# Row maxima of two key chunks taken with one VectorE operation in an attention kernel

## The chip, the cores and the metric

The kernel runs on one core of a Trainium2 chip. The metric is the device time of one execution in microseconds (us). Times of several executions are given as a median with the lowest and highest; the profile is of one more execution.

## What is computed

The reference is one transformer block with modulated layer norms: attention, then a soft mixture of experts. Only the attention concerns the change.

```python
h = _layernorm(x, axis=-1) * (1 + ca) + sa            # x: 2 x 2048 x 512
q = (h @ Wq + bq).reshape(b, t, 16, 32)               # 16 query heads of 32
k = (h @ Wk + bk).reshape(b, t, 4, 32)                # 4 key heads, each for 4 query heads
v = (h @ Wv + bv).reshape(b, t, 4, 32)
q, k = rope(q), rope(k)
attn = einsum('bikgd,bjkd->bkgij', qg, k) * 32 ** -0.5
attn = where(causal, attn, finfo(dt).min)
p = softmax(attn.astype(float32), axis=-1).astype(dt)
x = x + ga * (einsum('bkgij,bjkd->bikgd', p, v).reshape(b, t, 512) @ Wo)
...
```

The softmax is taken with the true maximum of each row of scores subtracted.

## The kernel before

Each of the two batches runs through four phases: the first layer norm with the weights' scaling, then projections and attention, then the output projection with the second layer norm, then the mixture. Queries, keys and values are kept as a high and a low 16-bit half. `q_stack` and `k_stack` hold, for one head, 96 rows: three stripes of 32, so that one product of 96 rows gives the scores with the low halves in; a 97th row holds the negated row maximum for the queries and ones for the keys.

**Projection stage.** `PROJ` lists 22 chunks, first the four key chunks of 512 tokens, then four query chunks, two of values and the other queries. For each chunk PE multiplies (L1537), VectorE adds bias and rotates into a slot of `turned`, a ring of three (L1155, L1156), POOL adds the two parts (L627), ScalarE writes the high half (L789), POOL the low half (L644), SP stores both into a scratch in HBM and loads them back as stripes (`stack_chunk`). From chunk 10 on, PE also makes the scores for the row maxima of heads 0 and 1 (L1220 on VectorE).

**Attention loop** (`attend`, one on each engine). Its 320 steps are 16 heads of 20 units. A unit is two key tiles by up to 512 queries, in two banks of PSUM. At step u PE makes the scores of unit u + 2 (`scores`, L1588), then the products for row maxima listed for the step (`score_rows`, L1546, the causal mask added by a product with the identity, L1549), then the value products of unit u - 2 (`values`, L1610). ScalarE takes the exponential of a unit (L819), which waits for the value products four units back. The low half of the exponentials, `p_lo`, is made on POOL (L667) or on VectorE (L1186), as the list `ON_POOL` says: in the first 14 heads VectorE has units 2, 5, 8, 12, 15 and 18 of the 20. The value products of a unit wait for its low half.

**Row maxima.** During head n the maxima of head n + 2 are made, so this work is in 14 heads of 16. For each tile i of 128 queries and each chunk p of 512 keys that it sees (`MAX_UNITS`, 40 in a head), PE writes one bank of up to 512 scores and VectorE reduces it to a column of `row_max` (`take_maximum`, L1164). The three banks 5, 6, 7 are a ring in the order of `maxima_ring`, two units in a step: an item waits until the item three before it has been read (`ring_free`). The ring also serves the turning of a head's maxima into a row (`maxima_row`: VectorE L1170, PE L1555, ScalarE L796) and, at every fourth head, four quarters of finished outputs (`turn`: VectorE L1205 and L1208, PE L1562, ScalarE L801). POOL divides a finished head by its sums (`normalise`, L652 and L655).

Every engine works off its own list in order, and waits on semaphores.

Of the kernel before, what the change touches and what calls it, by code (L numbers as in the profile page):

```python
# [15 lines left out]
BF16 = mybir.dt.bfloat16  # L16
# [53 lines left out]
LAST = [max(k for k, u in enumerate(UNITS) if u[0] == j) for j in range(4)]  # L70
MAX_UNITS = [(i, p) for i in range(NT) for p in range(i // 4 + 1)]
NA = len(MAX_UNITS)

AHEAD = 2
UT = H * NU
ON_POOL = [(u % 10 not in (2, 5, 8) if u < (H - AHEAD) * NU else u % 5 in (1, 3)) for u in range(UT)]
POOL_BEFORE = [sum(ON_POOL[:u]) for u in range(UT + 1)]

# [30 lines left out]

NM = (H - AHEAD) * NA  # L110
ROW_STEP = 1
SPLIT_STEPS = [9, 10]
# [5 lines left out]
def maxima_ring():  # L118

    at, items = [[] for _ in range(UT)], []  # L120
    for u in range(UT):
        n, k = divmod(u, NU)
        if n + AHEAD < H:
            at[u] += [("unit", n * NA + m) for m in range(k * NA // NU, (k + 1) * NA // NU)]
        if k == ROW_STEP and n + AHEAD - 1 < H:
            at[u].append(("row", n + AHEAD - 1))
        if n and n % G == 0 and k in TURN_STEPS:
            at[u].append(("turn", (n // G - 1) * 4 + TURN_STEPS.index(k)))
        items += at[u]
    bank = {item: MAX_BANKS[v % 3] for v, item in enumerate(items)}  # L130
    held = {item: items[v - 3] if v >= 3 else None for v, item in enumerate(items)}
    return at, bank, held
# [30 lines left out]
def program(nc, x, wq, bq, wk, bk, wv, bv, wo, gamma, beta, mu, scale, w1, b1, w2, b2, cond, wmod, cos_tab, sin_tab, out):  # L163
    mu_dram = nc.dram_tensor("mu_scratch", [P, E, 2 * KT * S], FP16, kind="Internal").ap()
    l_dram = nc.dram_tensor("logits_scratch", [E, S, T], F32, kind="Internal").ap()
    qk_dram = nc.dram_tensor("qk_scratch", [HKV + 1, 2, P, T], FP16, kind="Internal").ap()
    x1_dram = nc.dram_tensor("x1_scratch", [B, T, D], F32, kind="Internal").ap()
    keep = ExitStack()
    with keep:
# [3 lines left out]
        def sem(name):  # L173
# [8 lines left out]
        mask_qk = sb("mask_qk", [P, P], BF16)  # L182
        mask_kq = sb("mask_kq", [P, P], BF16)
        onesf = sb("onesf", [P, P], F32)
        ones_col = sb("ones_col", [P, 1], FP16)
# [68 lines left out]
        sin = sb("sin", [P, T], F32, ctx)  # L254
        neg_max = sb("neg_max", [P, NT], FP16, ctx)
        max_t = sb("max_t", [NT, P], FP16, ctx)
        o_rec = sb("o_rec", [P, 2, NT], F32, ctx)
# [9 lines left out]

        p_hi = p32[:, :, :].bitcast(BF16)[:, :, 1:4 * BANK:2]
        ctx.close()

# [66 lines left out]
        pj_ps, pj_sb, pj_sum, pj_hi, pj_lo = (  # L337
            sem(n) for n in ("pj_ps", "pj_sb", "pj_sum", "pj_hi", "pj_lo"))
        first_ps, first_max = sem("first_ps"), sem("first_max")
        a_ps, a_max, c_dve, c_ps, c_act, c_row = (sem(n) for n in ("a_ps", "a_max", "c_dve", "c_ps", "c_act", "c_row"))  # L340
# [62 lines left out]
        def _(sp):  # L403
# [30 lines left out]
            with sp.Fori(0, B) as b:  # L434
# [145 lines left out]
        def _(pool):  # L580
# [38 lines left out]
            with pool.Fori(0, B) as b:  # L619
# [9 lines left out]
                def low_halves(n):  # L629
# [43 lines left out]
                for n in range(NPJ):  # L673
                    add_turned(n + 1)
                    low_halves(n)
                attend()
# [57 lines left out]
        def _(act):  # L734
# [26 lines left out]
            with act.Fori(0, B) as b:  # L761
# [13 lines left out]
                def high_halves(n):  # L775
# [9 lines left out]
                    else:  # L785
# [3 lines left out]
                        act.activation(halves[:, m % 4, 0, :], t[:, 0:512], ACT.Copy).then_inc(pj_hi, 1)  # L789

                def maxima_row(r, bank):

                    act.wait_ge(c_ps, b * H + r + 1)
                    if r:
                        act.wait_ge(c_row, (b * H + r) * 16)
                    act.activation(max_t[:, :], ps[0:NT, bank, 0:P // 2].bitcast(FP16), ACT.Copy).then_inc(c_act, 1)  # L796
# [14 lines left out]
                def attend():  # L811
                    for u in range(UT):
# [7 lines left out]
                        for kind, i in (ITEMS_AT[u - 1] if u else []):  # L820
                            if kind == "row":
                                maxima_row(i, RING_BANK[kind, i])
                            elif kind == "turn":
                                outputs_quarter(i // 4, i % 4, RING_BANK[kind, i])
                    evacuate(H - 1, 3)

                for n in range(NPJ):
                    high_halves(n)
                    if n == N_FIRST - 1:
# [162 lines left out]
        def _(dve):  # L992
# [106 lines left out]
            with dve.Fori(0, B) as b:  # L1099
# [59 lines left out]
                def take_maximum(w):  # L1159

                    i, p = MAX_UNITS[w % NA]
                    cols = min((i + 1) * P - p * BANK, BANK)
                    dve.wait_ge(a_ps, b * NM + w + 1)
                    dve.reduce_max(row_max[:, (w // NA + AHEAD) % 2, i, p:p + 1], ps[:, RING_BANK["unit", w], 0:cols], AX.X).then_inc(a_max, 1)  # L1164

# [292 lines left out]
        def _(pe):  # L1458
# [46 lines left out]
            with pe.Fori(0, B) as b:  # L1505
# [36 lines left out]
                def score_rows(g, h, i, p, bank):  # L1542
# [7 lines left out]
                    return mm  # L1550

                def maxima_row(r, bank):

                    pe.wait_ge(c_dve, b * H + r + 1)
                    pe.transpose(ps[0:NT, bank, 0:P // 2].bitcast(FP16), neg_max[:, :], identh[:, :]).then_inc(c_ps, 1)  # L1555
# [9 lines left out]
                def ring_free(item):  # L1565

                    held = RING_HELD[item]
                    if held and held[0] == "unit":
                        pe.wait_ge(a_max, b * NM + held[1] + 1)
                    elif held and held[0] == "row":  # L1570
                        pe.wait_ge(c_act, b * H + held[1] + 1)
# [44 lines left out]
                def attend():  # L1616

                    pe.wait_ge(first_max, (b + 1) * (AHEAD * NF) + 2)
                    pe.wait_ge(pj_sb, (b + 1) * NPJ)
                    scores(0)  # L1620
                    scores(1)
                    for u in range(UT + LAG):
                        if u + 2 < UT:
                            scores(u + 2)
                        for kind, i in (ITEMS_AT[u] if u < UT else []):
                            if kind == "unit":
# [3 lines left out]
                                ring_free((kind, i))  # L1630
                                score_rows(n // G, n % G, *MAX_UNITS[i % NA], RING_BANK[kind, i]).then_inc(a_ps, 1)
                        if u >= LAG:
# [215 lines left out]
```

## Time and profile before

| | us |
|---|---|
| median of 3 executions | 3041.05 (3038.01 to 3042.16) |
| the profiled execution | 3040.56 |
| its span, first to last instruction | 3038.8 |
| busy in the span: PE / VectorE / POOL / ScalarE | 2490.4 / 1868.3 / 1337.5 / 1276.4 |

The engines are named PE (TensorE's products), PEld (its weight loads), DVE (VectorE), ACT (ScalarE), POOL (GpSimd) and SP (the queue that issues the loads and stores). Busy times are of one execution; the ends of PE's products are modelled, so its busy time is not its time at full rate. L1164 is line 1164 of the kernel before. In a row of instructions stand line, engine, operation, output and input, shapes and count; then busy time in us and mean duration in ns of one; then idle time before them and who ended it. An `x` with a number is a count.

### The profile page before, as it was taken

How to read it: one execution, taken by the hardware profiler on the slowest of the kernel's cores; microseconds unless marked ns; L12 is line 12 of the kernel's file. 1: busy time of each engine (PE TensorE's matmuls, PEld its weight loads, DVE VectorE, ACT ScalarE, POOL GpSimd, SP SyncE). 2: the span in 40 equal slices, each digit the busy share in tenths (PEclk: the TensorE clock that was granted, in tenths of full speed). 3: DMA queues.
4: the chain of work that ended last, by engine and by line, in shares of the span. 5: the costliest groups of instructions: out<-in, count | busy, mean ns of one | idle time of the engine just before them, and what ended most of it. 6: DMA issues, size and time to landing. Idle time of an engine off the chain costs nothing.

```text
span 3038.8 us, 57990 instructions
## 1 busy us (share of the span) xinstructions
PE 2490.4 (82%) x20992; PEld 1421.2 (47%) x21016; DVE 1868.3 (61%) x2802; ACT 1276.4 (42%) x1834; POOL 1337.5 (44%) x880
## 2 busy tenths in 40 slices
PE   6478888888717999999966898888873699999998
PEld 4444555555403444445433355555551344444544
DVE  3558999899684323333536799899968533333364
ACT  1132556566434344443212265665552534444421
POOL 0035888887651000004732488878866100000374
PEclk9579999999867999999987999999986699999999
DMA  4222000000101121223432210000001012221343
GB/s 178 102 75 91 13 18 13 7 2 2 39 28 46 70 73 53 72 69 101 151 121 88 71 40 13 18 7 2 2 11 56 32 63 72 71 73 63 92 133 116
DMA packets 110845, 178.32 MB, mean 59 GB/s; under 512 B 15813, under 2 KB 61894, under 8 KB 108774
## 3 DMA queue, kind: packets, MB, share of 16 engines
q1 hardware_dynamic: 110278, 170.38, 17.0%
q8 instruction: 178, 2.92, 0.4%
q10 hardware_dynamic: 288, 4.19, 0.3%
q14 instruction: 101, 0.83, 0.1%
HBM read 109.39 MB, written 65.01 MB: 57 GB/s over the span
## 4 chain that ended last, share of the span: by engine, by line
PE 47%; POOL 24%; issue 16%; DVE 7%; ACT 3%; DMA 1%; DVEq 1%; POOLq 0%; SPq 0%; ACTq 0%
POOL p_lo L667 19%; PE ps L1704 11%; PE ps L1727 11%; PE ps L1768 4%; PE ps L1771 4%; PE ps L1769 4%; PE ps L1717 2%; PE ps L1537 1%; PE ps L1745 1%; PE ps L1677 1%; POOL xf L690 1%; PE ps L1474 1%; PE ps L1546 1%; POOL cos L652 1%; PE ps L1751 1%
## 5 line engine op out<-in xcount | busy, mean ns | idle before, releaser
L667 POOL TENSOR_TENSOR p_lo<-p 128x1024 f16<-128x1024 f32 (+2 forms) x424 | 777.1, 1855 | 172.8 <-ACT p L819 171.3
L819 ACT ACTIVATE p<-ps 128x1024 f32<-128x1024 f32 (+2 forms) x640 | 569.8, 895 | 334.1 <-PE ps L1610 330.6
L1164 DVE TENSOR_REDUCE row_max<-ps 128x1 f32<-128x512 f32 (+2 forms) x1120 | 610.5, 601 | 76.0 <-PE ps L1549 44.6
L727 POOL TENSOR_TENSOR o_th<-o_th,token_max 128x512 f32<-128x512 f32 x128 | 190.3, 1512 | 985.2 <-ACT token_max L964 891.4
L1546 PE MATMUL ps<-k_stack,q_stack 96*128 96x512 f16 (+3 forms) x1280 | 391.9, 358 | 88.4 <-DVE row_max L1164 68.0
L1610 PE MATMUL ps<-v_stack,p 128*128 128x65 f16 x4352 | 365.4, 197 | 48.1 <-POOL p_lo L667 46.9
L1588 PE MATMUL ps<-q_stack,k_stack 97*128 97x512 f16 (+3 forms) x1280 | 373.2, 362 | 35.6 <-ACT p L819 30.3
L1610 PEld LDWEIGHTS ps<-v_stack,p 128*128 128x128 bf16 x4352 | 316.4, 100 | 106.0 <-POOL p_lo L667 65.0
L1610 PE MATMUL ps<-v_stack,p_lo 128*128 128x65 f16 x4352 | 363.9, 197 | 0.0
L1704 PE MATMUL ps<-xn_th,mu_ring 128*128 128x512 f16 x1024 | 327.2, 387 | 11.8 <-ACT o_th L914 7.6
L1186 DVE TENSOR_TENSOR p_lo<-p 128x1024 f16<-128x1024 f32 (+1 forms) x216 | 314.2, 1459 | 29.5 <-ACT p L819 29.5
L1354 DVE TENSOR_REDUCE half_max<-l_st 128x1 f32<-128x1024 f32 x64 | 78.1, 1220 | 397.9 <-ACT l_st L909 397.9
L1727 PE MATMUL ps<-xln_h,o_tl 128*128 128x512 f16 x1024 | 320.2, 379 | 0.0
L1610 PEld LDWEIGHTS ps<-v_stack,p_lo 128*128 128x128 f16 x4352 | 302.8, 100 | 21.5 <-issue 3.9
L1546 PEld LDWEIGHTS ps<-k_stack,q_stack 96*128 96x128 f16 x1280 | 121.6, 99 | 268.2 <-DVE row_max L1164 152.9
L1424 DVE TENSOR_TENSOR o_tl<-o_th 128x512 f16<-128x512 f32 x128 | 162.0, 1278 | 94.2 <-ACT o_th L944 84.2
L1704 PE MATMUL ps<-xn_tl,mu_ring 128*128 128x512 f16 x512 | 198.1, 387 | 0.0
L1769 PE MATMUL ps<-so_l,o_th 128*128 128x512 f16 x512 | 194.1, 379 | 0.0
L1727 PE MATMUL ps<-xln_l,o_tl 128*128 128x512 f16 x512 | 194.0, 379 | 0.0
L1768 PE MATMUL ps<-so_h,o_th 128*128 128x512 f16 x512 | 193.7, 378 | 0.0
L1373 DVE TENSOR_TENSOR o_tl<-ps,o_tl 128x512 f16<-128x512 f32 x128 | 85.2, 686 | 176.2 <-ACT o_tl L919 176.2
L1771 PE MATMUL ps<-so_h,o_tl 128*128 128x512 f16 x512 | 193.3, 378 | 0.0
(234 smaller groups left out, 4060.3 us busy)
## 6 DMA issues: line engine op xcount, KB each, us to landing
logits_scratch<-l_st SPq DMA_DIRECT2D x64, 512.0 KB, 4.2
o_th<-logits_scratch SPq DMA_DIRECT2D x128, 256.0 KB, 3.0
w_sb<-in_L_ffn_W_dram SPq DMA_DIRECT2D x64, 256.0 KB, 2.8
q_stack<-qk_scratch SPq DMA_DIRECT2D x96, 128.0 KB, 2.9
qk_scratch<-o_tl SPq DMA_DIRECT2D x40, 256.0 KB, 2.2
mu_ring<-mu_scratch SPq DMA_DIRECT2D x32, 256.0 KB, 5.0
x_scratch<-xf SPq DMA_DIRECT2D x32, 256.0 KB, 2.0
xn_th<-x_scratch SPq DMA_DIRECT2D x8, 1024.0 KB, 8.4
```

The source lines that it names most:

```text
L667: pool.tensor_tensor(p_lo[:, u % 4, 0:w], p32[:, u % 4, 0:w], p_hi[:, u % 4, 0:w], ALU.subtract).then_inc(lo_pool, 1)
L819: act.activation(p32[:, u % 4, 0:w], scores_of(u, w), ACT.Exp, scale=SM_SCALE).then_inc(exp_done, 1)
L1164: dve.reduce_max(row_max[:, (w // NA + AHEAD) % 2, i, p:p + 1], ps[:, RING_BANK["unit", w], 0:cols], AX.X).then_inc(a_max, 1)
L1186: dve.tensor_tensor(p_lo[:, u % 4, 0:w], p32[:, u % 4, 0:w], p_hi[:, u % 4, 0:w], ALU.subtract).then_inc(lo_dve, 1)
L1546: mm = pe.matmul(ps[:, bank, 0:w], q_stack[0:SROWS, g % 2, h, i * P:(i + 1) * P], k_stack[0:SROWS, g, p * BANK:p * BANK + w], start=True, ...
L1588: mm = pe.matmul(ps[:, bank, col:col + QC - q0], k_stack[:, g, kt * P:(kt + 1) * P], q_stack[:, g % 2, h, j * QC + q0:(j + 1) * QC], start ...
L1610: mm = pe.matmul(ps[:, 4, qt * VW:(qt + 1) * VW], part[:, u % 4, at:at + P], v_stack[:, g, kt, :], start=(kt == 0 and qt == 0 and part is ...
L1704: mm = pe.matmul(ps[:, q, :], mu_ring[:, t % 3, left, k, :], right[:, k, q * BANK:(q + 1) * BANK], start=(m == 0), stop=(m == 3 * KT - 1))
L1727: mm = pe.matmul(ps[:, 6, :], num_t[:, r, left, a, :], (xln_h, xln_l)[right][:, a, :], start=(a == 0 and left == right), stop=(a == NT - 1 ...
L1768: pe.matmul(ps[:, t % NB, :], c_hi[:, r, at], so_h[:, e, :], start=(e == 0), stop=False)
L1769: pe.matmul(ps[:, t % NB, :], c_hi[:, r, at], so_l[:, e, :], start=False, stop=False)
L1771: pe.matmul(ps[:, t % NB, :], c_lo[:, r, at], so_h[:, e, :], start=False, stop=(e == E - 1))
```

## The change

The larger of two numbers is one of them plus the positive part of the difference. For two neighbouring key chunks A and B, the scores against B - A are made by a product with the keys' difference; ScalarE takes their positive part (Relu, `gain_of`, after the exponential of the next step's unit) into a 16-bit SBUF tile `gain`; the scores against A are made as before in a bank; one VectorE operation adds the bank and `gain` and takes the row maximum of the sum. In a head 12 pairs are so formed, and 16 chunks stay single, in place of 40 chunks. The differences of the keys, in two halves, are made in the projection stage (`difference` and `low_difference` on POOL, `high_difference` on ScalarE), stored to scratch and loaded back as stripes ahead of the residual's load. A pair's difference item comes one step before its unit in the order of the ring, and has a bank of its own. Steps are dealt by a cost of columns instead of by count. VectorE's units of low halves in the first 14 heads become 1, 4, 7, 10, 13, 16 and 19.

```diff
-MAX_UNITS = [(i, p) for i in range(NT) for p in range(i // 4 + 1)]
+def max_units():
+    units = []
+    for i in range(NT):
+        paired = [p for p in (0, 2) if p + 1 <= i // 4 and (p + 1 < i // 4 or i % 4 >= 2)]
+        for p in range(i // 4 + 1):
+            if p in paired:
+                units.append((i, p, True))
+            elif p - 1 not in paired:
+                units.append((i, p, False))
+    return units
...
+MAX_COST = [BANK if pair else min((i + 1) * P - p * BANK, BANK) + P // 2 for i, p, pair in MAX_UNITS]
+MAX_STEP = [sum(MAX_COST[:m]) * NU // sum(MAX_COST) for m in range(NA)]
...
-ON_POOL = [(u % 10 not in (2, 5, 8) if u < (H - AHEAD) * NU else u % 5 in (1, 3)) for u in range(UT)]
+ON_POOL = [(u % 20 not in (1, 4, 7, 10, 13, 16, 19) if u < (H - AHEAD) * NU else u % 5 in (1, 3)) for u in range(UT)]
...
-            at[u] += [("unit", n * NA + m) for m in range(k * NA // NU, (k + 1) * NA // NU)]
+            at[u] += [("diff", n * NQ + PAIRS_BEFORE[m]) for m in range(NA) if MAX_STEP[m] == k + 1 and MAX_UNITS[m][2]]
+            at[u] += [("unit", n * NA + m) for m in range(NA) if MAX_STEP[m] == k]
...
+                    if blk == KB and c % 2:
+                        sp.wait_ge(kd_lo, b * 2 + c // 2 + 1)
+                        settle(sp)
+                        load(kd_dram[c // 2].rearrange("a p t -> p a t"), d_halves[:, c // 2], st_kd)
...
                 stack_chunk(*before)
+                sp.wait_ge(st_kd, (b + 1) * 32)
+                settle(sp)
+                sp.wait_ge(pj_sb, (b + 1) * NPJ)
+                settle(sp)
+                for pair in range(2):
+                    for row, part in enumerate((0, 0, 1)):
+                        src = kd_dram[pair, part].rearrange("(h p) t -> p h t", p=DH)
+                        load(d_stack[pair][0][row * DH:(row + 1) * DH], src[:, 0:3], ld_kd)
+                        load(d_stack[pair][1][row * DH:(row + 1) * DH], src[:, 3:4], ld_kd)
                 load(x_st, x[b].rearrange("(t p) d -> p t d", p=P), ld_xr)
...
+                def difference(r):
+                    t0, t1 = (turned[:, T_SLOT[2 * r + a]] for a in range(2))
+                    pool.wait_ge(pj_sum, b * NCK + 2 * r + 2)
+                    pool.tensor_tensor(t1[:, 512:1024], t1[:, 0:512], t0[:, 0:512], ALU.subtract).then_inc(kd_sum, 1)
+                def low_difference(r):
+                    pool.wait_ge(kd_hi, b * 2 + r + 1)
+                    pool.tensor_tensor(d_halves[:, r, 1, :], turned[:, T_SLOT[2 * r + 1]][:, 512:1024], d_halves[:, r, 0, :],
+                                       ALU.subtract).then_inc(kd_lo, 1)
...
+                def high_difference(r):
+                    act.wait_ge(kd_sum, b * 2 + r + 1)
+                    act.activation(d_halves[:, r, 0, :], turned[:, T_SLOT[2 * r + 1]][:, 512:1024], ACT.Copy).then_inc(kd_hi, 1)
+                def gain_of(d, bank):
+                    act.wait_ge(a_diff, b * NDIFF + d + 1)
+                    if d >= 3:
+                        act.wait_ge(a_max, b * NM + pair_unit(d - 3) + 1)
+                    act.activation(gain[:, d % 3, :], ps[:, bank, :], ACT.Relu).then_inc(a_gain, 1)
...
                     dve.wait_ge(a_ps, b * NM + w + 1)
+                    if pair:
+                        d = w // NA * NQ + PAIRS_BEFORE[w % NA]
+                        dve.wait_ge(a_gain, b * NDIFF + d + 1)
+                        settle(dve)
+                        dve.tensor_tensor_reduce(gain[:, d % 3, :], ps[:, RING_BANK["unit", w], :], gain[:, d % 3, :], 1.0, -3e38, ALU.add, ALU.max,
+                                                 row_max[:, (w // NA + AHEAD) % 2, i, p:p + 1]).then_inc(a_max, 1)
+                        return
...
+                def score_gains(g, h, i, p, bank):
+                    three, one = d_stack[p // 2]
+                    keys = three[:, g] if g < 3 else one[:, 0]
+                    diagonal = p + 1 == i // 4
+                    mm = pe.matmul(ps[:, bank, :], q_stack[0:SROWS, g % 2, h, i * P:(i + 1) * P], keys, start=True, stop=not diagonal)
+                    if diagonal:
+                        for a in range(i % 4, 4):
+                            mm = pe.matmul(ps[:, bank, a * P:(a + 1) * P], identb[:, :], (mask_qk if a == i % 4 else mask_all)[:, :],
+                                           start=False, stop=(a == 3))
+                    return mm
...
+                    elif held and held[0] == "diff":
+                        pe.wait_ge(a_gain, b * NDIFF + held[1] + 1)
...
+                            elif kind == "diff":
+                                n = i // NQ + AHEAD
+                                if i == 0:
+                                    pe.wait_ge(ld_kd, (b + 1) * (12 * 16))
+                                ring_free((kind, i))
+                                score_gains(n // G, n % G, *MAX_UNITS[pair_unit(i) % NA][0:2], RING_BANK[kind, i]).then_inc(a_diff, 1)
```

## Rows read from the trace of the kernel before

**Rows 1.** Busy us by stage: from:to, length, engines with instruction counts, clock, DMA

```profile
290.00:710.00 420.00, 364.92 (x4932) 236.76 (x4930) 390.76 (x614) 248.97 (x326) 356.35 (x203) 0.96 0.05 15
...
1745.00:2165.00 420.00, 364.14 (x4918) 235.91 (x4918) 388.94 (x611) 250.64 (x328) 356.69 (x204) 0.96 0.05 16
```

**Rows 2.** The negated maxima's instructions, 620 to 810 us: durations, first and last start

```profile
L1170 DVE TENSOR_REDUCE neg_max<-row_max x5: 220/220/220, 620.3 to 754.0; 128x16 f16<-128x64 f32 x5
```

**Rows 3.** Busy us, 320 to 720 us: PE, PEld, DVE, ACT, POOL

```profile
320.00:720.00 400.00, 346.93 (x4690) 225.43 (x4687) 369.76 (x581) 237.83 (x311) 335.71 (x191) 0.96 0.03 9
```

**Rows 4.** Waits, 320 to 720 us: waiting <- waited for: us, times, longest

```profile
ACT p L819 <- PE ps L1610: 130.4, 164, 2.8
PEld ps L1546 <- DVE row_max L1164: 66.8, 96, 2.5
...
PEld ps L1610 <- POOL p_lo L667: 21.1, 24, 1.1
...
PEld ps L1588 <- ACT p L819: 10.4, 29, 0.7
```

**Rows 5.** The chain of waits, 320 to 720 us, shares by line

```profile
by line: POOL p_lo L667 59.3%; issue 31.0%; POOL cos L652 2.4%; POOL sin L652 2.3%; DVE row_max L1164 1.4%; PE ps L1610 0.8%; PE ps L1588 0.6%; POOLq L666 0.6%; PE ps L1546 0.6%; ACT p L819 0.4%; DVE p_lo L1186 0.2%; POOL o_sb L655 0.2%; PO
```

**Rows 6.** Groups of instructions by form, 320 to 720 us

```profile
L1164 DVE TENSOR_REDUCE row_max<-ps 128x1 f32<-128x512 f32 x335 | 216.2, 680 | 14.2 <-PE ps L1546 12.6
L667 POOL TENSOR_TENSOR p_lo<-p 128x1024 f16<-128x1024 f32 x96 | 201.8, 2119 | 58.5 <-ACT p L819 58.5
...
L1186 DVE TENSOR_TENSOR p_lo<-p 128x1024 f16<-128x1024 f32 x48 | 77.4, 1613 | 0.0
L667 POOL TENSOR_TENSOR p_lo<-p 128x896 f16<-128x896 f32 x36 | 63.4, 1760 | 0.9 <-ACT p L819 0.3
...
L667 POOL TENSOR_TENSOR p_lo<-p 128x384 f16<-128x384 f32 x35 | 42.6, 1217 | 3.0 <-ACT p L819 2.9
...
L1164 DVE TENSOR_REDUCE row_max<-ps 128x1 f32<-128x384 f32 x48 | 26.5, 552 | 14.5 <-PE ps L1549 14.5
...
L1164 DVE TENSOR_REDUCE row_max<-ps 128x1 f32<-128x256 f32 x48 | 19.8, 413 | 0.0
...
L1186 DVE TENSOR_TENSOR p_lo<-p 128x896 f16<-128x896 f32 x12 | 15.9, 1321 | 0.0
...
L1164 DVE TENSOR_REDUCE row_max<-ps 128x1 f32<-128x128 f32 x48 | 13.4, 280 | 0.0
...
L1186 DVE TENSOR_TENSOR p_lo<-p 128x384 f16<-128x384 f32 x12 | 9.5, 790 | 0.0
```

**Rows 7.** Nearest durations, of the whole execution and of 320 to 720 us

```profile
L1373 DVE TENSOR_TENSOR o_tl<-ps,o_tl 128x512 f16<-128x512 f32 x128 | 85.2, 686 | 176.2 <-ACT o_tl L919 176.2
L919 ACT ACTIVATE o_tl<-ps 128x512 f16<-128x512 f32 x128 | 72.9, 596 | 140.8 <-PE ps L1717 140.8
L819 ACT ACT_TABLE_LOAD x2 | 2.6, 1283 | 0.0
...
L819 ACT ACTIVATE p<-ps 128x384 f32<-128x384 f32 x48 | 23.5, 489 | 38.4 <-PE ps L1610 38.4
...
L1174 DVE RECIPROCAL o_rec<-cos 128x16 f32<-128x16 f32 x6 | 1.5, 245 | 0.0
```

**Rows 8.** Durations of two POOL lines: ns minimum/median/maximum, first and last start

```profile
L644 POOL TENSOR_TENSOR o_tl<-o_th,o_tl x40: 1151/1155/1163, 186.3 to 1744.4; 128x512 f16<-128x512 f32 x40
...
L667 POOL TENSOR_TENSOR p_lo<-p x424: 817/1888/2882, 288.6 to 2261.5; 128x1024 f16<-128x1024 f32 x81, 128x384 f16<-128x384 f32 x32, 128x896 f16<-128x896 f32 x29
```

**Rows 9.** Instructions in order of time: start, us; and the issues of one load

```profile
194.97 1.36 SPq L405 DMA_DIRECT2D k_stack<-qk_scratch  x3
...
290.22 0.39 SPq L405 DMA_DIRECT2D xn_tl<-in_L_attn_x_dram  x1
...
296.16 0.54 PE L1546 MATMUL ps<-k_stack,q_stack 96*128 96x512 f16 x2
...
q_stack<-qk_scratch SPq DMA_DIRECT2D x96, 128.0 KB, 2.9
```

More of the change, by code:

```diff
@@ L70 @@
 LAST = [max(k for k, u in enumerate(UNITS) if u[0] == j) for j in range(4)]
-MAX_UNITS = [(i, p) for i in range(NT) for p in range(i // 4 + 1)]
+def max_units():
[8 more added lines that the diff above has]
+    return units
+MAX_UNITS = max_units()
 NA = len(MAX_UNITS)
+MAX_COST = [BANK if pair else min((i + 1) * P - p * BANK, BANK) + P // 2 for i, p, pair in MAX_UNITS]
+PAIRS_BEFORE = [sum(pair for _, _, pair in MAX_UNITS[:m]) for m in range(NA + 1)]
+NQ = PAIRS_BEFORE[NA]
+MAX_STEP = [sum(MAX_COST[:m]) * NU // sum(MAX_COST) for m in range(NA)]
 AHEAD = 2
 UT = H * NU
-ON_POOL = [(u % 10 not in (2, 5, 8) if u < (H - AHEAD) * NU else u % 5 in (1, 3)) for u in range(UT)]
+ON_POOL = [(u % 20 not in (1, 4, 7, 10, 13, 16, 19) if u < (H - AHEAD) * NU else u % 5 in (1, 3)) for u in range(UT)]
 POOL_BEFORE = [sum(ON_POOL[:u]) for u in range(UT + 1)]
@@ L110, with pair_unit @@
 NM = (H - AHEAD) * NA
+NDIFF = (H - AHEAD) * NQ
+PAIR_UNITS = [m for m in range(NA) if MAX_UNITS[m][2]]
+def pair_unit(d):
+    return d // NQ * NA + PAIR_UNITS[d % NQ]
 ROW_STEP = 1
@@ L166, in program @@
     qk_dram = nc.dram_tensor("qk_scratch", [HKV + 1, 2, P, T], FP16, kind="Internal").ap()
+    kd_dram = nc.dram_tensor("kd_scratch", [2, 2, P, BANK], FP16, kind="Internal").ap()
     x1_dram = nc.dram_tensor("x1_scratch", [B, T, D], F32, kind="Internal").ap()
@@ L183, in program @@
         mask_kq = sb("mask_kq", [P, P], BF16)
+        mask_all = sb("mask_all", [P, P], BF16)
         onesf = sb("onesf", [P, P], F32)
@@ L255, in program @@
         neg_max = sb("neg_max", [P, NT], FP16, ctx)
+        gain = sb("gain", [P, 3, BANK], FP16, ctx)
         max_t = sb("max_t", [NT, P], FP16, ctx)
@@ L268, in program @@
         p_hi = p32[:, :, :].bitcast(BF16)[:, :, 1:4 * BANK:2]
+        w_h_rest = w_h[:, 0:2, :].rearrange("p k n -> p (k n)")[0:SROWS, T:T + BANK]
+        w_l_rest = w_l[:, :, :].rearrange("p k n -> p (k n)")[0:SROWS, 2 * T:2 * T + 3 * BANK]
+        x_t_rest = x_t[:, :, :].rearrange("p k t -> p (k t)").bitcast(FP16)[0:SROWS, 0:BANK]
+        sin_rest = sin.bitcast(FP16)[0:SROWS, 0:3 * BANK]
+        d_stack = [(three.rearrange("p (h t) -> p h t", h=3), one.rearrange("p (h t) -> p h t", h=1))
+                   for three, one in ((w_l_rest, w_h_rest), (sin_rest, x_t_rest))]
+        d_halves = o_tl[:, 0, :].rearrange("p (r a n) -> p r a n", r=2, a=2)
         ctx.close()
@@ L338, in program @@
             sem(n) for n in ("pj_ps", "pj_sb", "pj_sum", "pj_hi", "pj_lo"))
+        kd_sum, kd_hi, kd_lo, st_kd, ld_kd, a_diff, a_gain = (sem(n) for n in ("kd_sum", "kd_hi", "kd_lo", "st_kd", "ld_kd", "a_diff", "a_gain"))
         first_ps, first_max = sem("first_ps"), sem("first_max")
@@ L609, in _ @@
             pool.tensor_copy(pick_b2[:, :], pick_f[:, :]).then_inc(consts, 1)
+            pool.memset(mask_all[:, :], NEG).then_inc(consts, 1)
             pool.sem_inc(o_done, 2)
@@ L674, in _ @@
                     add_turned(n + 1)
+                    if n in (0, 2):
+                        difference(n // 2)
+                    elif n in (1, 3):
+                        low_difference(n // 2)
                     low_halves(n)
@@ L824, in attend @@
                                 outputs_quarter(i // 4, i % 4, RING_BANK[kind, i])
+                            elif kind == "diff":
+                                gain_of(i, RING_BANK[kind, i])
                     evacuate(H - 1, 3)
                 for n in range(NPJ):
+                    if n in (1, 3):
+                        high_difference(n // 2)
                     high_halves(n)
@@ L1159, in take_maximum @@
                 def take_maximum(w):
-                    i, p = MAX_UNITS[w % NA]
+                    i, p, pair = MAX_UNITS[w % NA]
                     cols = min((i + 1) * P - p * BANK, BANK)
                     dve.wait_ge(a_ps, b * NM + w + 1)
+                    if pair:
[5 more added lines that the diff above has]
+                        return
                     dve.reduce_max(row_max[:, (w // NA + AHEAD) % 2, i, p:p + 1], ps[:, RING_BANK["unit", w], 0:cols], AX.X).then_inc(a_max, 1)
@@ L1616, in attend @@
                 def attend():
+                    pe.wait_ge(consts, 18)
                     pe.wait_ge(first_max, (b + 1) * (AHEAD * NF) + 2)
@@ L1630, in attend @@
                                 ring_free((kind, i))
-                                score_rows(n // G, n % G, *MAX_UNITS[i % NA], RING_BANK[kind, i]).then_inc(a_ps, 1)
+                                score_rows(n // G, n % G, *MAX_UNITS[i % NA][0:2], RING_BANK[kind, i]).then_inc(a_ps, 1)
+                            elif kind == "diff":
+                                n = i // NQ + AHEAD
[3 more added lines that the diff above has]
+                                score_gains(n // G, n % G, *MAX_UNITS[pair_unit(i) % NA][0:2], RING_BANK[kind, i]).then_inc(a_diff, 1)
                         if u >= LAG:
```

## The prediction

> **What bounds the kernel now.** I began with the table by stage [rows 1]: in each batch the same 420 us stretch holds the attention loop of the 14 heads that also take maxima for a later head, and there VectorE is busy 93% (390.76 of 420), POOL 85%, PE 87% and ScalarE 59%; the second batch repeats the first within 0.5%. The change works almost only in these two stretches. The row maxima are turned once per head, so their negation marks the heads: five of them from 620.3 to 754.0 us [rows 2] make (754.0 - 620.3) / 4 = 33.4 us a head. The window from 320 to 720 us holds 12 heads, so its busy times over 12 are the loads of one head [rows 3]: VectorE 30.8, PE 28.9, POOL 28.0, ScalarE 19.8 us. A head takes 2.6 us more than its most loaded engine.
>
> Then who waits for whom [rows 4]: PE waits for VectorE's maxima 66.8 us, for POOL 21.1 and for ScalarE 10.4, together 98.3 us or 8.2 a head. PE's true need is therefore nearer 33.4 - 8.2 = 25.2 us than the modelled 28.9. The reader is to see that PE stands longest before score banks that VectorE has not read yet. The chain of waits tells it differently [rows 5]: of this stretch it gives 59.3% to POOL's low halves and 1.4% to the maxima. Both engines are close to full, and which of them paces is the open point; the load says VectorE, the chain says POOL.
>
> **The change part by part, for one head.** *Maxima.* From the loop bounds, 40 reductions per head become 16, with 12 pair operations and 12 ScalarE positive parts beside them; 12 pairs replace 24 reductions. By form [rows 6] the old ones cost (216.2 + 26.5 + 19.8 + 13.4) / 12 = 23.0 us. The 16 left are six of 512 columns (0.645 each, 216.2 / 335), two of 384 (0.552), four of 256 (0.413) and four of 128 (0.280): 7.7 us. Removed: 15.3. (Neighbours of these rows overlap by some tenths of a us; I leave that out.)
>
> *The pair operation* (add a bank and a 16-bit SBUF tile, write 16 bits, maximum beside it) has no row of its own. Nearest is the addition of a bank and a 16-bit tile over 512 columns, 0.686 us [rows 7]. Below, it can hardly cost less than the plain 512-column reduction, 0.645. Above, if the maximum is written by a second small instruction, the 16-element reciprocal is the nearest row, 0.245, together 0.93. I take 0.686: 12 of them 8.2 us, with ends 7.7 and 11.2.
>
> *Low halves moved from POOL to VectorE.* VectorE had units of 1024 (four), 896 and 384 columns in a head and gets three, two and two; POOL had eight, three and three and keeps nine, two and two. By form VectorE goes from (77.4 + 15.9 + 9.5) / 12 = 8.6 to 3 x 1.613 + 2 x 1.321 + 2 x 0.790 = 9.1, plus 0.5. POOL goes from 8 x 2.119 + 3 x 1.760 + 3 x 1.217 = 25.9 to 9 x 2.119 + 2 x 1.760 + 2 x 1.217 = 25.0, minus 0.9.
>
> So VectorE needs 30.8 - 15.3 + 8.2 + 0.5 = 24.2 us a head (27.2 at the upper price), and POOL 28.0 - 0.9 = 27.1.
>
> *ScalarE.* A 512-column bank copied to 16 bits takes 0.596 us [rows 7]; below, the 384-column exponential takes 0.489, and the new operation is wider. I take 0.596: 12 x 0.596 = 7.2, ScalarE 19.8 + 7.2 = 27.0. It runs in line between two exponentials. What covers it: ScalarE waits for PE's value products 130.4 us in 164 waits, 0.80 us each [rows 4], and the difference scores come ahead of those products in PE's order, so the positive part falls into that wait. Without the cover each costs its 0.596. Since ScalarE and POOL are then equally full and work one after the other on the same units, I charge a fifth, 0.12 us for each, 1.4 us a head. That is a choice between 0 and 7.2; twice my value, 2.8, is the upper end of the forecast's own range, and the full price is a rival.
>
> A rule against this part: the Trainium skill, ScalarE: Activation LUTs, section Rules for kernel authors, says to do a relu on VectorE and not on ScalarE. By that rule VectorE would get twelve more operations, by the row for a bank (0.686) 8.2 us, 32.4 in all and above the 30.8 it has now; no run here shows it, and the row decides for ScalarE.
>
> *PE.* A pair takes two products of 512 columns where it took two of up to 512. Only in the pairs that end with i = 6 and i = 14 is the second 128 columns wider and has one more 128-column masking product, in a head four such small pieces, hidden in PE's 8.2 us of waits. There are still 40 ring items a head on three banks, so no bank is asked for more often; 12 of the holders are now ScalarE instead of VectorE, and the pair operation waits for both.
>
> *Key differences in the projection stage.* Four POOL operations of 1.155 us [rows 8] and two ScalarE ones per batch. They sit in the first four chunks, whose slots are a ring of three, so that a late one has two chunks to catch up; SP issues two more stores, each after a wait that is over by then. I charge 1 us per batch, bounds 0 and 4 x 1.155 = 4.6.
>
> *Loading the differences.* SP now issues 12 loads ahead of the residual's load, which went at 290.22 us [rows 9]. Three loads of key chunks take 1.36 to issue, 0.45 each, so the twelfth goes at 290.22 + 11 x 0.45 = 295.2; a load from that scratch lands 2.9 us after its issue, so 298.1. PE reaches the first difference item where it now starts the maxima of step 4, 296.16: it waits 2 us per batch. Behind them in SP's queue stand the residual's load, not needed in this stage, and head 1's maxima row, needed 18 steps later.
>
> **The sum.** The most loaded engine falls from 30.8 to 27.1 us (POOL, ScalarE 27.0). A head is 27.1 + 2.6 + 1.4 = 31.1, so 2.3 saved; over 14 heads and 2 batches 64.4. Less 2 x 2 and 2 x 1: 58. The profiled execution took 3040.56 us (span 3038.8), 0.5 under the median 3041.05: 3040.6 - 58 = 2983. With 0 in place of 1.4: 3.7 x 28 - 6 = 98, so 2943. With 2.8: 0.9 x 28 - 6 = 19, so 3022.
>
> **The rivals.**
> A, POOL already paces: the chain's 59.3% [rows 5] speaks for it, PE's 66.8 us against 21.1 [rows 4] against it. Then a head follows POOL's load: 33.4 x 27.1 / 28.0 = 32.3, 1.1 x 28 - 6 = 25 saved, 3016.
>
> B, slower: the positive part holds up the next exponential, and through it the low half and the values. At full price, 7.2 us a head against the 66.8 / 12 = 5.6 us of waits removed: 1.6 x 28 + 6 = 51, 3092. It decides from 5.6 / 12 = 0.46 us per positive part. ScalarE's 0.80 us waits speak against it; for it, that ScalarE would then be as full as POOL.
>
> C, the pair operation streams twice, 2 x 0.686 = 1.37: VectorE 30.8 - 15.3 + 0.5 + 16.4 = 32.4, 1.6 x 28 + 6 = 51, again 3092. It decides from 1.23 us. No row speaks for it, none excludes it.
>
> D, the pair operation slows POOL as VectorE's low halves do. POOL's 1024-column form has a mean of 2.119 against a median of 1.888 [rows 6, 8]: 8 x 0.23 = 1.85 us a head beside 8.6 us of VectorE low halves, 0.22 per us. Then 8.2 x 0.22 = 1.8 more, POOL 28.9, a head 33.4 x 28.9 / 28.0 = 34.5, 1.1 x 28 + 6 = 37, 3078. Against it: POOL's subtraction in the projection stage stays at 1151 to 1163 ns in 40 [rows 8] while VectorE adds banks and tables there.
>
> E, the positive part needs another function table: 2 x 336 loads of 1.283 us [rows 7] make 862, 3903. Two loads at the exponential's line for 640 exponentials, with plain copies among them, show it for copies only. The Trainium skill, ScalarE: Activation LUTs, section Table sets, puts relu in every set; by it E does not come, and no run before shows it.
>
> **How the numbers follow.** Forecast 0.58 (2943 to 3022); A 0.17; still faster than 2943 0.05; B 0.09; C 0.04; D 0.03; E 0.01; within 0.2% (6 us, what a measurement here can tell) 0.03. Faster 0.58 + 0.17 + 0.05 = 0.80, same 0.03, slower 0.17. The range for 8 in 10 takes in A and some of both neighbours: 2930 to 3036.
>
> **What would show it.** The pair row near 0.69 us and VectorE near 24 of some 31 us a head; PE's waits for VectorE well under 66.8 us in 12 heads; the new ScalarE row near 0.60 with no third table load; POOL's share above 85%; one PE wait of about 2 us for the loaded differences per batch. Wrong if PE's waits move to ScalarE one for one (B), or if POOL's operations lengthen (D).

## The result and the profile after

The changed kernel takes 3026.77 us (median of 6), the kernel before 3041.23 beside it: ratio 0.9952, 95% interval 0.9939 to 0.9966. One of the six executions of the kernel before took 12563.51 us; the ratio leaves it out. The change is faster, by 14.5 us and not by the 58 forecast: outside the forecast's own range of 2943 to 3022, inside the wider one of 2930 to 3036. The profiled execution has a span of 3022.7 us.

Two tables of busy time of the changed kernel: first by stage, as [rows 1], then 320 to 720 us, as [rows 3] (from:to, length, PE, PEld, VectorE, ScalarE, POOL, clock, DMA).

```profile
290.00:710.00 420.00, 369.13 (x5015) 243.88 (x5014) 327.46 (x631) 327.14 (x484) 354.44 (x191) 0.97 0.06 17
...
1740.00:2160.00 420.00, 368.93 (x5081) 244.45 (x5079) 326.67 (x634) 330.64 (x489) 356.67 (x192) 0.98 0.06 17
...
320.00:720.00 400.00, 351.60 (x4854) 234.09 (x4853) 312.83 (x611) 314.24 (x466) 339.78 (x184) 0.97 0.04 10
```

VectorE fell from 93% to 78% of the stage, ScalarE rose from 59% to 78%; POOL stayed at 84 to 85%, where the prediction wanted it above 85%. The negated maxima mark the heads; first the changed kernel's, then 14 of the kernel before.

```profile
L1260 DVE TENSOR_REDUCE neg_max<-row_max x14: 219/220/221, 324.4 to 747.7; 128x16 f16<-128x64 f32 x14
```

```profile
L1170 DVE TENSOR_REDUCE neg_max<-row_max x14: 219/220/221, 321.0 to 754.0; 128x16 f16<-128x64 f32 x14
```

Over 13 intervals a head takes (747.7 - 324.4) / 13 = 32.6 us, against (754.0 - 321.0) / 13 = 33.3 before; the first mark comes 3.4 us later. So 9.7 us are saved over these intervals of the first batch, and 3.4 of them are lost ahead of the first mark. A window of 400 us now holds 400 / 32.6 = 12.3 heads, so the loads of a head are VectorE 25.5, ScalarE 25.6, POOL 27.7 us. Waits and chain of the same window, as [rows 4] and [rows 5]:

```profile
ACT p L898 <- PE ps L1714: 56.0, 61, 1.7
...
PEld ps L1636 <- DVE row_max L1254: 39.0, 38, 3.5
...
PEld ps L1692 <- ACT p L898: 20.8, 75, 0.4
PEld ps L1714 <- POOL p_lo L731: 14.8, 11, 1.4
...
by line: POOL p_lo L731 60.7%; issue 34.9%; POOL cos L716 1.9%; POOL sin L716 1.9%; POOLq L730 0.6%; POOL o_sb L719 0.2%; POOL w_l L719 0.1%
```

PE waits for VectorE less often, 38 times in place of 96, but longer, up to 3.5 us. The maxima have left the chain; POOL's low halves have not. By form, as [rows 6] and [rows 7]:

```profile
L731 POOL TENSOR_TENSOR p_lo<-p 128x1024 f16<-128x1024 f32 x110 | 231.9, 2124 | 51.1 <-ACT p L898 51.1
...
L1251 DVE CUSTOM_DVE_ANT_0 gain<-ps,gain 128x512 f16<-128x512 f32 x148 | 100.6, 686 | 57.0 <-PE ps L1636 53.8 <-issue 1.6 <-ACT gain L868 0.5
L868 ACT ACTIVATE gain<-ps 128x512 f16<-128x512 f32 x146 | 86.3, 600 | 6.5 <-PE ps L1650 4.2 <-PE ps L1647 1.8 <-DVE row_max L1251 0.3
...
L1276 DVE TENSOR_TENSOR p_lo<-p 128x1024 f16<-128x1024 f32 x36 | 54.6, 1516 | 0.0
...
L1276 DVE TENSOR_TENSOR p_lo<-p 128x896 f16<-128x896 f32 x24 | 45.9, 1913 | 0.0
L731 POOL TENSOR_TENSOR p_lo<-p 128x896 f16<-128x896 f32 x26 | 43.6, 1678 | 8.5 <-ACT p L898 8.5
L731 POOL TENSOR_TENSOR p_lo<-p 128x384 f16<-128x384 f32 x24 | 40.5, 1688 | 0.0
...
L1251 DVE DVE_READ_ACCUMULATOR2_ANT row_max<- 128x1 f32 x148 | 12.1, 82 | 0.0
```

The prices of the new operations are right. POOL's 384-column form is not: 1.688 us in place of 1.217, as the new list puts it beside VectorE's 896-column form, itself 1.913 in place of 1.321. (The last section shows what such a meeting does.)

### The profile page after: what moved, and what is told of

The parts are those of the page before. It is cut to its first block, busy times and chain, and to the rows that moved or that the text cites. A ratio compares the mean times of both kernels' runs of the same rounds, so it can differ in the third digit from the quotient of the medians.

```text
span 3022.7 us, 59505 instructions
## 1 busy us (share of the span) xinstructions
PE 2484.3 (82%) x21048; PEld 1427.9 (47%) x21072; DVE 1718.4 (57%) x2830; ACT 1440.3 (48%) x2174; POOL 1338.0 (44%) x861
## 4 chain that ended last, share of the span: by engine, by line
PE 47%; POOL 24%; issue 16%; DVE 6%; ACT 3%; DMA 2%; DVEq 1%; POOLq 0%; SPq 0%; ACTq 0%
POOL p_lo L731 19%; PE ps L1815 11%; PE ps L1838 11%; PE ps L1879 4%; PE ps L1882 4%; PE ps L1880 4%; PE ps L1828 2%; PE ps L1627 1%; PE ps L1856 1%; PE ps L1788 1%; POOL xf L758 1%; PE ps L1564 1%; PE ps L1862 1%; DVE row_max L1310 1%; PE ps L1636 1%
## 5 line engine op out<-in xcount | busy, mean ns | idle before, releaser
L1276 DVE TENSOR_TENSOR p_lo<-p 128x1024 f16<-128x1024 f32 (+2 forms) x244 | 341.8, 1405 | 32.0 <-ACT p L898 32.0
L1636 PE MATMUL ps<-k_stack,q_stack 96*128 96x512 f16 (+3 forms) x944 | 296.0, 346 | 69.8 <-DVE row_max L1254 47.8
L1251 DVE CUSTOM_DVE_ANT_0 gain<-ps,gain 128x512 f16<-128x512 f32 x336 | 228.4, 686 | 130.8 <-PE ps L1636 124.0
L1254 DVE TENSOR_REDUCE row_max<-ps 128x1 f32<-128x128 f32 x448 | 216.4, 501 | 77.8 <-PE ps L1636 45.1
L868 ACT ACTIVATE gain<-ps 128x512 f16<-128x512 f32 x336 | 198.7, 600 | 17.7 <-PE ps L1650 13.3
```

What stands on the lines that cost most here:

```text
L1251: dve.tensor_tensor_reduce(gain[:, d % 3, :], ps[:, RING_BANK["unit", w], :], gain[:, d % 3, :], 1.0, -3e38, ALU.add, ALU.max, row_max[:, ...
L1276: dve.tensor_tensor(p_lo[:, u % 4, 0:w], p32[:, u % 4, 0:w], p_hi[:, u % 4, 0:w], ALU.subtract).then_inc(lo_dve, 1)
L1636: mm = pe.matmul(ps[:, bank, 0:w], q_stack[0:SROWS, g % 2, h, i * P:(i + 1) * P], k_stack[0:SROWS, g, p * BANK:p * BANK + w], start=True, ...
```

## The experiments

Theories: P, POOL's low halves pace the loop; S, ScalarE's positive parts in line took the gain; V, VectorE's ring of score banks still paces. The others are told where they are tested. Ratios are to the kernel before, run beside each; its medians were 3037.5 to 3041.2 us, so that times of different experiments compare to some 4 us.

**One more low half off POOL.**

```diff
-ON_POOL = [(u % 20 not in (1, 4, 7, 10, 13, 16, 19) if ...
+ON_POOL = [(u % 20 not in (1, 3, 6, 8, 11, 13, 16, 18) if ...
```

> The changed kernel with eight low halves a head on VectorE (units 1, 3, 6, 8, 11, 13, 16, 18) in place of seven; nothing else differs. Theory P (POOL's low halves pace the attention loop, before and after): POOL has 28.1 us a head in the changed kernel and loses 1152 columns, about 2.3 us; at the same ratio of head to POOL load a head is 30.3 in place of 33.0, some 2950, and at least 40 us below the changed kernel, so at most 2985. Theory S (ScalarE's positive parts in line took the gain): 3015 to 3035, as POOL is not what is waited for. Theory V (VectorE's ring of score banks still paces): slower than the changed kernel, 3035 to 3060, as VectorE gets some 1.7 us a head more.

2996.26 us, ratio 0.9866 (0.9849 to 0.9882): 30 us under the changed kernel (26 by the ratios), though VectorE got more work. The time lies in none of the three ranges: faster than V and S allow, and slower than P's 2985.

**Narrow positive parts.**

```diff
-                    act.activation(gain[:, d % 3, :], ps[:, bank, :], ACT.Relu)...
+                    w = BANK if d < 3 else P
+                    act.activation(gain[:, d % 3, 0:w], ps[:, bank, 0:w], ACT.Relu)...
...
-                        act.activation(... ACT.Exp, scale=SM_SCALE)...
+                        act.activation(... ACT.Exp, scale=SM_SCALE / 64)...
```

> The changed kernel with the positive part taken over 128 columns in place of 512, from the fourth one on, so 0.27 us in place of 0.60, and the exponential's scale divided by 64; row maxima and weights are then others. Theory P: within 10 us of the changed kernel, 3017 to 3037. Theory S: 12 x 0.33 = 4 us a head less on the path, at least half of it seen: 2915 to 2975. Theory V: as P.

3024.96 us, ratio 0.9955 (0.9939 to 0.9972), as the changed kernel. In its window ScalarE spends half as much on them:

```profile
L869 ACT ACTIVATE gain<-ps 128x128 f16<-128x128 f32 x147 | 40.5, 276 | 5.8 <-PE ps L1651 4.2 <-PE ps L1648 0.9 <-DVE row_max L1252 0.3
```

S falls: 86.3 - 40.5 = 46 us less ScalarE time in 400 buy nothing. What the positive parts cost by being there at all is not shown by this.

**VectorE relieved in the kernel before.**

```diff
-                        act.activation(... ACT.Exp, scale=SM_SCALE)...
+                        act.activation(... ACT.Exp, scale=SM_SCALE / 64)...
...
-                    dve.reduce_max(... ps[:, RING_BANK["unit", w], 0:cols], AX.X)...
+                    dve.reduce_max(... ps[:, RING_BANK["unit", w], 0:cols // 2], AX.X)...
```

> The kernel before with each of the 40 reductions over the first half of its columns, and the exponential's scale divided by 64; row maxima and weights are then others. This relieves VectorE by about 9 us a head with no work on ScalarE and none moved. Theory P: 3020 to 3045, as VectorE was not what POOL waited for. Theory S and theory V: the relief is seen as it was forecast for the change, 2950 to 2985.

3007.32 us, ratio 0.9896 (0.9878 to 0.9914): 30 us off, between the theories. VectorE did hold the kernel before, but for half of what was forecast. Its load falls to 312.81 us in 12.5 heads, 25.1 a head, as low as in the changed kernel, and POOL is then the busiest, 90% (358.62 of 400).

The negated maxima cut the loop into heads, and the heads differ. Every fourth has VectorE's splitting of finished outputs into halves (L1205, L1208). First the window of the run; then, columns alike, a plain head and a splitting one of the kernel before; then both with halved reductions:

```profile
320.00:720.00 400.00, 345.91 (x4882) 229.62 (x4879) 312.81 (x606) 247.40 (x326) 358.62 (x200) 0.99 0.03 9
```

```profile
487.00:518.20 31.20, 27.32 (x393) 17.83 (x390) 29.50 (x49) 19.03 (x25) 27.86 (x17) 1.00 0.05 15
415.90:454.20 38.30, 32.08 (x416) 20.83 (x413) 35.23 (x50) 22.58 (x29) 28.29 (x16) 0.91 0.05 13
```

```profile
448.40:479.30 30.90, 26.80 (x387) 17.89 (x385) 24.26 (x48) 18.84 (x25) 28.82 (x17) 1.00 0.05 15
412.70:448.40 35.70, 30.92 (x419) 20.18 (x417) 27.64 (x51) 22.51 (x30) 29.68 (x17) 0.95 0.05 13
```

In a plain head 5.2 us less of VectorE buy 0.3 us; VectorE did not pace it. The splitting head is 2.6 us shorter. Of the 16.0 us that 13 heads of the first batch save, 10.3 lie in the three that split and 4.2 in the three right behind them.

**The two parts alone.** The new list in the kernel before, and the pairs with the old list.

```diff
-ON_POOL = [(u % 10 not in (2, 5, 8) if ...
+ON_POOL = [(u % 20 not in (1, 4, 7, 10, 13, 16, 19) if ...
```

> The kernel before with the changed kernel's list of low halves alone (VectorE has units 1, 4, 7, 10, 13, 16, 19 of 20 in place of 2, 5, 8, 12, 15, 18). Theory P: POOL's load by form falls by 0.9 us a head or, as the changed kernel's profile has it, not at all: 3015 to 3042. Theory V: VectorE, the most loaded, gets 0.5 us a head more: 3050 to 3065. Theory S: as V, since the positive parts are not in it.

3053.12 us, ratio 1.0050 (1.0033 to 1.0067): slower, 16 us. That is V's range (and S's) and not P's. POOL's load is not the reason: 326.60 us in 11.8 heads, 27.6 a head against 28.0.

```diff
-ON_POOL = [(u % 20 not in (1, 4, 7, 10, 13, 16, 19) if ...
+ON_POOL = [(u % 10 not in (2, 5, 8) if ...
```

> The changed kernel with the list of low halves of the kernel before (VectorE has units 2, 5, 8, 12, 15, 18): the pairs alone. Theory P (POOL's low halves pace, by their time): POOL's share is the same 27.7 to 28 us a head, so 3020 to 3040. Theory L (where in the head the low halves lie decides, and the new list costs 15 us here as it did alone): 3000 to 3016, near the halved reductions' 3007.

3002.24 us, ratio 0.9877 (0.9861 to 0.9893). So the pairs are worth 37 us and the list takes 23 of them back. The time is in L's range and again not in P's: POOL's load is above the changed kernel's, 358.94 us in 12.6 heads or 28.5 a head, and the kernel is faster. A plain head and a splitting one, cut at the negated maxima as above, in the changed kernel; then both with the old list:

```profile
485.90:516.80 30.90, 27.49 (x391) 18.32 (x389) 24.20 (x50) 24.80 (x37) 27.80 (x16) 1.00 0.06 16
416.90:454.90 38.00, 32.10 (x418) 21.43 (x417) 28.77 (x52) 28.33 (x41) 27.54 (x16) 0.91 0.04 13
```

```profile
449.70:480.30 30.60, 27.46 (x391) 18.25 (x390) 24.78 (x49) 24.80 (x37) 28.25 (x17) 1.00 0.05 15
414.30:449.70 35.40, 29.78 (x422) 19.85 (x420) 28.36 (x51) 28.33 (x41) 30.31 (x17) 1.00 0.05 14
```

38.0 against 35.4 us with splitting, 30.9 against 30.6 plain: most of the list's loss (7.2 of 10.2 us over 13 heads of the first batch) is in the three heads a batch that split. There the new list puts the low half of unit 10 between VectorE's two splittings. VectorE's rows of that place, PE's row that waits for the bank behind them, and two stretches of 4 us:

```profile
431.93 2.44 DVE L1295 CAST w_h<-o_sb 128x2048 f16<-128x2048 f32 x1
434.30 1.71 DVE L1276 TENSOR_TENSOR p_lo<-p 128x896 f16<-128x896 f32 x1
435.93 0.54 DVE L1254 TENSOR_REDUCE row_max<-ps 128x1 f32<-128x384 f32 x1
...
436.53 0.61 PE L1636 MATMUL ps<-k_stack,q_stack 96*128 96x512 f16 x1 [2.96 <-DVE row_max L1254]
...
432.00:436.00 4.00, 1.57 (x22) 0.83 (x20) 4.00 (x5) 1.71 (x3) 4.00 (x3) 0.92 0.00 0
436.00:440.00 4.00, 3.47 (x29) 2.43 (x30) 4.00 (x6) 0.98 (x2) 1.76 (x1) 0.50 0.02 4
```

While PE stands there for 2.96 us, TensorE's granted clock falls, and for 436 to 440 us it is 0.50, the lower of its two levels, 1.2 in place of 2.4 GHz. Over the whole head it is 0.91, with the old list 1.00. How the 2.6 us divide between the wait and the clock is not shown.

**VectorE's low halves without operands.** Is POOL slow by itself, or because VectorE reads SBUF at the same time?

```diff
+                            if u < (H - AHEAD) * NU:
+                                dve.memset(p_lo[:, u % 4, 0:w], 0.0).then_inc(lo_dve, 1)
+                            else:
...
```

> The changed kernel in which VectorE's low halves of the first 14 heads are filled with zeros in place of subtracted: same places and waits, no SBUF operand is read, so the output lacks those low halves. Theory K (VectorE's and POOL's low halves take the SBUF from each other, and POOL paces): POOL's 1024-column operation falls from 2.12 to some 1.89 us and its 384-column one from 1.69 to 0.83, POOL from 27.7 to near 24.4 us a head, a head by 1.5 to 3.3 us: 2930 to 2985. Theory L or ScalarE as the pace: POOL's idle time grows and the total stays at 3010 to 3030.

> As the filled low halves (2937.5 us), but filled with a small 16-bit constant that is not zero, so that the fill takes about one cycle an element, some 1.1 us for 1024 columns against 0.49 for the zero fill and 1.2 to 2.3 for the subtraction; the output lacks the true low halves. Theory K (POOL slowed by VectorE's operand reads): POOL's durations stay at their lone values and the time within 25 us of the zero fill, at most 2963. Theory B (VectorE's long operation, in line ahead of the score banks, held them up, and the zero fill was short): at least half the way back to 3026, so 2980 or more.

2937.50 us, ratio 0.9661 (0.9645 to 0.9677), and with the slow fill 2941.34, ratio 0.9678 (0.9662 to 0.9694). POOL's and VectorE's rows, first with the fill of zeros, then with the slow one:

```profile
L731 POOL TENSOR_TENSOR p_lo<-p 128x1024 f16<-128x1024 f32 x121 | 228.2, 1903 | 53.2 <-ACT p L898 53.2
...
L731 POOL TENSOR_TENSOR p_lo<-p 128x384 f16<-128x384 f32 x28 | 26.1, 932 | 2.6 <-ACT p L898 2.6
```

```profile
L731 POOL TENSOR_TENSOR p_lo<-p 128x1024 f16<-128x1024 f32 x121 | 228.2, 1903 | 55.4 <-ACT p L898 55.4
...
L1277 DVE MEMSET p_lo<- 128x1024 f16 x39 | 35.6, 912 | 6.3 <-issue 6.3
```

K holds, B falls. POOL's operations go to 1.903 and 0.93 us whatever the fill's length, and 85 to 89 us of the kernel go with them. The slow fill is 0.91 us for 1024 columns, not the 1.1 expected, but nearly twice the zero fill's 0.485, and some 4 us is all that costs. The part that VectorE's operand reads take from POOL is 27.7 - 330.28 / 13.7 = 3.6 us a head (its POOL load in the same window, in 13.7 heads). The Trainium skill, GPSIMD Engine Reference, section Key points, says that GpSimd shares its SBUF interfaces with VectorE and contends with instructions of two SBUF inputs. The trace agrees for the low halves, which have two SBUF inputs; beside the pair operation, which has one, POOL stays at 1.903.

**Half of POOL's columns.**

```diff
+                            if 8 <= u < (H - AHEAD) * NU:
+                                w = w // 2
                             pool.tensor_tensor(p_lo[:, u % 4, 0:w], ...
```

> The changed kernel with POOL's low halves of the first 14 heads over half their columns; the other half keeps older values, so the output is another. POOL falls by some 11 us a head. Theory P: at least 60 us off the changed kernel, at most 2965, until PE (25 us a head) and ScalarE (26) bind, at least 2850. Theory L or S: within 20 us of the changed kernel.

2941.81 us, ratio 0.9674 (0.9658 to 0.9691): P. The time and the chain of waits are then near those with the fill of zeros: PE's scores 21.3% and values 18.3%, ScalarE's exponential 16.5% here, 21.5%, 18.0% and 16.8% there, POOL's low halves 1.4% there.

**Other lists.** Ten of 20 (every odd unit), nine, and the changed list with two units exchanged:

> The changed kernel with VectorE taking every odd unit (10 of 20) in the first 14 heads. Theory K with both engines' operations counted at their lone durations: 0.8 us a head less than with eight, about 2975. Theory V (VectorE, 89% busy with eight, is the next bound): 2995 to 3025.

> The changed kernel with nine units on VectorE (1, 3, 5, 7, 9, 11, 13, 17, 19): ten without unit 15. If VectorE's load still costs with ten (88% busy there), faster than 2987; if POOL's time and contention decide, slower than 2987 by some 0.7 us a head, 2995 to 3010.

> The changed kernel with VectorE's units 4 and 10 (896 columns, each beside a 384-column unit on POOL) exchanged for 5 and 11 (384 columns). VectorE loses 1024 columns in a head and POOL gains them, some 1.7 us. Theory load (POOL's columns decide): slower than the changed kernel, 3035 to 3070. Theory L (the place decides: the two pairs of neighbours that run at the same time on both engines): 2995 to 3018, toward the old list's 3002.

Ten: 2987.02 us, ratio 0.9829 (0.9812 to 0.9845), between K's figure and V's range. Nine: 2991.24, ratio 0.9837 (0.9821 to 0.9854), between its two expectations; the intervals overlap, so nine and ten are not told apart. They are the fastest that leave no work out. The exchange: 3025.02, ratio 0.9948 (0.9931 to 0.9964), the same as the changed kernel: neither the added POOL columns (357.76 us in 12.3 heads, 29.1 a head) nor the new neighbours moved it, so both expectations missed. With ten, POOL is busy 302 of 400 us and the chain is spread:

```profile
320.00:720.00 400.00, 359.74 (x5056) 240.49 (x5053) 351.21 (x673) 327.23 (x488) 302.30 (x155) 0.99 0.04 10
...
by line: PE ps L1692 17.9%; PE ps L1714 17.8%; issue 16.6%; PE ps L1636 12.8%; ACT p L898 11.6%; PE ps L1647 6.1%; DVE row_max L1254 5.4%; DVE p_lo L1276 2.0%; PE ps L1695 1.8%; ACT gain L868 1.6%; PE ps L1639 1.6%; PE ps L1664 1.2%; ACT si
```

**Ten without pairs.**

> The kernel before (no pairs) with ten units on VectorE as in the 2987 us kernel. VectorE, 30.8 us a head there, would get some 3 us more: if it binds there, 3090 to 3150, and the pairs are what makes the ten units possible. If the order of the low halves alone gave the gain of 2987: below 3020.

3056.45 us, ratio 1.0049 (1.0032 to 1.0066). Neither range holds it, but it is slower than before: VectorE is at 388 of 400 us there. The pairs are worth 67 to 69 us under this list and 37 under the old one; what VectorE's free time is worth depends on what it is given to do.

**The splittings apart.**

```diff
-SPLIT_STEPS = [9, 10]
+SPLIT_STEPS = [9, 12]
```

> The changed kernel with VectorE's second splitting of finished outputs at step 12 in place of 10 (three heads a batch have it). Theory G (in those heads the two splittings and unit 10's low half between them hold the score banks for 8 us; the new list's loss against the old is mostly there, 37 to 39 us a head against 35.5): those heads near 35.5, 8 to 16 us off in all, 3010 to 3018. If the loss lies elsewhere: 3021 to 3030.

> Ten odd units on VectorE (2987 us) with the splittings at steps 10 and 12, where VectorE has no low half. Theory G: heads with splitting from 37.3 to about 35, 14 us off: 2970 to 2978. If not: 2983 to 2992.

3049.39 us, ratio 1.0036 (1.0022 to 1.0050), and 2997.24, ratio 0.9863 (0.9847 to 0.9880): both slower than with the steps 9 and 10, so G's forecasts missed. G itself is not refuted by the first: there the second splitting (L1298) stands right ahead of unit 13's low half, which then meets two of POOL's, and the head (414.7 to 456.8 us) has a granted clock of 0.88. The second run, with no low half at those steps, is slower too, and that G does not explain. For the first, VectorE's rows in order of time, then POOL's:

```profile
438.71 2.29 DVE L1298 TENSOR_TENSOR w_h<-o_sb,w_h 128x2048 f16<-128x2048 f32 x1
440.92 2.91 DVE L1276 TENSOR_TENSOR p_lo<-p 128x1024 f16<-128x1024 f32 x1
...
439.87 2.88 POOL L731 TENSOR_TENSOR p_lo<-p 128x1024 f16<-128x1024 f32 x1 [4.19 <-ACT p L898]
442.93 2.65 POOL L731 TENSOR_TENSOR p_lo<-p 128x1024 f16<-128x1024 f32 x1 [0.18 <-ACT p L898]
```

## Why the prediction was wrong

The sign was right and the size four times too large. Point by point:

- *Prices of the new operations: right.* The pair operation 0.686 us, with a second small instruction of 0.082 that writes the maximum; the positive part 0.600. VectorE came to 25.5 us a head against 24.2 forecast (12 x 0.082 = 1.0 of it is the second instruction), ScalarE to 25.6 against 27.0.
- *Positive parts under the wait for the values: covered, and the 1.4 us a head too much.* Made 12 x 0.32 = 3.9 us a head shorter, they change nothing. Rival B falls with it. C, D and E do not happen: no second pass, POOL at 1.903 us beside the pair operation, and two table loads at the exponential as before. POOL's operations did lengthen, the sign named for D, but by VectorE's low halves. (D's 1.888 is the median of three widths together [rows 8]; the lone 1024-column operations take 1.89.)
- *Loads ahead of the loop: right.* In the first batch PE waits 1.43 us for them where 2 was forecast, and the last is issued at 296.79 where it was 295.2.

```profile
296.79 0.44 SPq L443 DMA_DIRECT2D x_t<-kd_scratch  x1
...
298.76 0.55 PE L1647 MATMUL ps<-w_l,q_stack 96*128 96x512 f16 x1 [1.43 <-DMA x_t<-kd_scratch]
```

- *"POOL goes from ... 25.9 to ... 25.0, minus 0.9": wrong.* I priced the moved units by the old rows, as if a duration belonged to a form. On both engines it depends on what the other does then; the 384-column form rose to 1.688 us on POOL, and POOL's load fell by 0.3, 28.0 to 27.7.
- *"A head is 27.1 + 2.6 + 1.4 = 31.1": the step that failed.* The 2.6 us above the most loaded engine were an average over unlike heads, and I carried them from VectorE to POOL. A head took 32.6, 4.9 above POOL's load. VectorE held the kernel before in the heads that split and those right behind them; in plain heads its relief buys 0.3 us, and there the chain's 59.3% for POOL [rows 5] was the better sign than the loads. Of the 9.7 us saved over 13 heads, the three that split gave 2.0, where the halved reductions gave 10.3. The pairs had freed them too (35.4 us with the old list), and the new list took it back (38.0).
- *Rival A, at 0.17, came nearer, in part by luck.* It had POOL's low halves as the pace. But its rule, that a head follows POOL's load, gives 33.4 x 27.7 / 28.0 = 33.0 for the 32.6 measured, and 33.4 x 28.5 / 28.0 = 34.0 with the old list, where a head took 31.8. Its own 32.3 rested on the same 0.9.
- *The list taken as a small cost of 0.5 us on VectorE.* It is 23 us of loss beside the pairs, more than half of their gain. Seen in a splitting head is PE's wait behind unit 10's low half and the lower clock after it. That these are the whole cause is not shown: neither moving the splittings nor exchanging units 4 and 10 mended it.

## What to carry to other kernels

When two engines share a kind of work, price a moved piece by the two together, and try the split anew after any change that frees one of them: with the pairs in, the kernel is 14, 37 or 52 us under the one before by the list alone. Where the loads and the chain of waits name different engines, one experiment that takes work from each (half the columns will do) tells what a relief can bring, before the relief is built. Read it by kinds of head: an average over heads with different limits hid where VectorE's relief would act.

## What was not expected of the hardware

VectorE's and POOL's subtractions of two SBUF operands do not overlap: the one that starts first takes its lone time, and the other stands until it is done. Alone, 1024 columns take 1.90 us on POOL and 1.22 on VectorE, 3.12 one after the other. The lone ones in the changed kernel, in order of time:

```profile
441.15 1.22 DVE L1276 TENSOR_TENSOR p_lo<-p 128x1024 f16<-128x1024 f32 x1
...
442.23 1.90 POOL L731 TENSOR_TENSOR p_lo<-p 128x1024 f16<-128x1024 f32 x1 [4.47 <-ACT p L898]
```

Two that meet, with VectorE's first; then two with POOL's first:

```profile
571.65 1.21 DVE L1276 TENSOR_TENSOR p_lo<-p 128x1024 f16<-128x1024 f32 x1
571.68 2.94 POOL L731 TENSOR_TENSOR p_lo<-p 128x1024 f16<-128x1024 f32 x1 [3.31 <-ACT p L898]
```

```profile
701.28 1.89 POOL L731 TENSOR_TENSOR p_lo<-p 128x1024 f16<-128x1024 f32 x1 [3.26 <-ACT p L898]
...
701.30 2.95 DVE L1276 TENSOR_TENSOR p_lo<-p 128x1024 f16<-128x1024 f32 x1
```

In the changed kernel's trace 36 such pairs of 1024 columns overlap by more than 0.15 us and meet no third; in all 36 the first has its lone time, and from the first start to the last end pass 2.97 us. The 2.91, 2.88 and 2.65 us in the fence on the splittings are such waits in a row. So the busy time of either engine counts time in which it stands.
